# A two-layer graph block: who makes row block 0 fp8, which row block opens the tail, and a last row block in halves

**Trace summary.** How to read it: one execution, slowest core, us unless ns; L and a number is a source line. 1 busy time by engine, 2 the same in 40 slices (tenths; PEclk the granted TensorE clock), 3 DMA queues, 4 the chain that set the end, 5 groups by cost and what they waited for, 6 DMA issues and landing times.

```text
span 976.1 us, 12433 instructions
## 1 busy us (share of the span) xinstructions
PE 925.2 (95%) x4354; PEld 432.3 (44%) x4354; DVE 732.9 (75%) x1248; ACT 623.2 (64%) x905; POOL 0.2 (0%) x4
## 2 busy tenths in 40 slices
PE   2779999999999999999999999999999989999996
PEld 0334443443444444444444444444444435444453
DVE  7878888999999988887979797987777333343453
ACT  6889999999798796959586877675847130000001
POOL 0000000000000000000000000000000000000000
PEclk9899999999999999999999999999999999999999
DMA  9999999999999998989898999898989240000001
GB/s 382 397 412 422 420 405 400 422 421 421 412 403 399 407 376 322 414 293 390 317 378 338 408 360 400 332 382 325 370 297 364 103 172 22 22 12 12 33 33 45
DMA packets 42545, 298.78 MB, mean 306 GB/s; under 512 B 4720, under 2 KB 4976, under 8 KB 7024
## 3 DMA queue, kind: packets, MB, share of 16 engines
q1 hardware_dynamic: 42480, 297.95, 76.9%
HBM read 293.73 MB, written 4.19 MB: 305 GB/s over the span
## 4 chain that ended last, share of the span: by engine, by line
PE 81%; DMA 8%; ACT 5%; DVE 4%; issue 2%; DVEq 0%; ACTq 0%; SPq 0%
PE bank_first L946 33%; PE bank_unit L983 20%; PE bank_both L953 18%; DMA adj_ring<-adj_dram 8%; ACT signs L480 3%; PE bank_unit L973 2%; PE bank_again L953 2%; PE bank_z L918 2%; PE bank_again L973 1%; PE bank_first L973 1%; DVE f_ring L650 1%; DVE f_ring L645 1%; DVE unpacked L605 1%; PE bank_first L918 1%; ACT acc L414 1%
## 5 line engine op out<-in xcount | busy, mean ns | idle before, releaser
L946 PE MATMUL bank_first<-f_ring,h_parts 128*128 128x512 fp8e4 x1944 | 502.4, 383 | 36.7 <-DVE h_parts L633 21.5
L645 DVE SCALAR_TENSOR_TENSOR f_ring<-adj_ring,columns 128x2048 fp8e4<-128x2048 f32 x140 | 318.4, 2288 | 35.3 <-PE bank_both L953 26.9
L946 PEld LDWEIGHTS bank_first<-f_ring,h_parts 128*128 128x128 f16 x1944 | 190.3, 99 | 271.3 <-DVE h_parts L633 27.1
L472 ACT ACTIVATE signs<-adj_ring 128x2048 uint8<-128x2048 uint32 x140 | 267.5, 1911 | 41.3 <-DMA adj_ring<-adj_dram 39.9
L480 ACT ACTIVATE signs<-adj_ring 128x1024 uint8<-128x1024 uint32 x232 | 259.9, 1128 | 12.6 <-DMA adj_ring<-adj_dram 10.2
L953 PE MATMUL bank_both<-f_ring,x_parts 128*128 128x512 fp8e4 x856 | 255.5, 380 | 0.0
L983 PE MATMUL bank_unit<-unpacked,x_parts 128*128 128x512 fp8e4 x992 | 221.7, 381 | 3.8 <-DVE x_parts L739 2.9
L650 DVE TENSOR_SCALAR f_ring<-adj_ring 128x2048 fp8e4<-128x2048 f32 x119 | 144.8, 1222 | 25.0 <-PE bank_both L953 14.4
L983 PEld LDWEIGHTS bank_unit<-unpacked,x_parts 128*128 128x128 f16 x992 | 97.3, 98 | 119.0 <-issue 3.7
L700 DVE TENSOR_SCALAR unpacked<-packed 128x128 uint32<-128x128 uint32 (+1 forms) x340 | 61.9, 255 | 92.0 <-PE bank_unit L983 92.0
L953 PEld LDWEIGHTS bank_both<-f_ring,x_parts 128*128 128x128 f16 x856 | 83.9, 98 | 101.7 <-issue 1.1
(11 more groups left out here) (67 smaller groups left out, 313.3 us busy)
## 6 DMA issues: line engine op xcount, KB each, us to landing
adj_ring<-adj_dram SPq DMA_DIRECT2D x266, 1024.0 KB, 7.9
x_parts<-adj_dram SPq DMA_DIRECT2D x6, 1024.0 KB, 24.5
acc<-x_dram SPq DMA_DIRECT2D x4, 1024.0 KB, 9.9
adj_ring<-x_dram SPq DMA_DIRECT2D x1, 4096.0 KB, 12.9
out_dram<-adj_ring SPq DMA_DIRECT2D x16, 256.0 KB, 2.0
w_sb<-w_dram SPq DMA_DIRECT2D x1, 64.0 KB, 20.3
b_sb<-b_dram SPq DMA_DIRECT2D x1, 64.0 KB, 22.7
```

The lines of the kernel that those rows point to most:

```text
L472: nc.scalar.activation(signs[:, SCALAR_TOOK[i] % 2, :], words, ACT.Sign, accum_out=filled_direct[:, k:k + 1]).then_inc(scalar_took, 1)
L645: nc.vector.scalar_tensor_tensor(out=to, in0=word, scalar=1.0, in1=code.broadcast_to([P, CHUNK]), op0=ALU.is_equal, op1=ALU.mult, saturate ...
L946: last = nc.tensor.matmul(bank_first[v.row % 2][:, :], part[:, v.c * TPC + t, :], adj_tile, start=i == FIRST_OF[v.row] and t == 0 and part ...
```

**Timings so far.**

| | before |
|---|---|
| time, median of 3 runs (lowest to highest) | 978.56 us (978.07 to 979.21) |
| the profiled execution's own time | 978.23 us |
| its span in the profile | 976.1 us |
| TensorE matmul busy | 925.2 us (95%) |
| VectorE busy | 732.9 us (75%) |
| ScalarE busy | 623.2 us (64%) |
| read from HBM | 293.73 MB |

**Task.**

```python
h = jnp.maximum(_layernorm(x, axis=-1), 0.0)     # x: 8192 x 128
neigh1 = adj @ h                                 # adj: 8192 x 8192, zeros and ones, fp32 in memory
x1 = jax.nn.swish(neigh1 @ W + b)                # W: 128 x 128
neigh2 = adj @ x1
x2 = jax.nn.swish(neigh2 @ W + b)
return x + x2
```

**Change tried.** VectorE takes every chunk of row block 0; before, ScalarE made chunks 9, 11 and 13 fp8 between its high parts. Two low parts move to other places in VectorE's list, and ScalarE's Silu stands behind its last high part. The tail begins with row block 5 (five groups left, in units of two, two and one) in place of row block 2 (four groups left, two units). The last row block of the tail (13) goes through sum, product, bias, swish, residual and store in two halves, with a bank of PSUM for each.

```diff
-MADE_BY_SCALAR = (9, 11, 13)
...
-LOW_AFTER = {0: (0,), 3: (1, 2), 4: (3,), 6: (4,), 8: (5,), 10: (6,), 13: (7,)}
-
-TAIL_ROWS = (2, 3, 4, 5, 6, 7, 1, 8, 14, 9, 0, 10, 11, 12, 15, 13)
+LOW_AFTER = {0: (0,), 3: (1, 2), 4: (3,), 6: (4,), 8: (5,), 11: (6,), 12: (7,)}
+
+TAIL_ROWS = (5, 2, 3, 4, 6, 7, 1, 8, 14, 9, 0, 10, 11, 12, 15, 13)
...
+        HALVES = [slice(k * NB // 2, (k + 1) * NB // 2) for k in range(2)]
+        LAST_Z = bank_first
...
             for t, (rb, _) in enumerate(TAIL_ITEMS):
+                if t == RB - 1:
+                    for k in range(2):
+                        sp.wait_ge(residual_added, t + 1 + k)
+                        sp.dma_start(half_tiles(out_v, rb, k), half_tiles(x_all, rb, k)).then_inc(out_stored, 16)
+                    continue
...
-            def make_f8(i):
-
-                sc.wait_ge(visit_used, USED[i] - F8_SLOTS)
-
-                sc.wait_ge(pack_steps, PACK_STEP[INDEX[0, 1, "pack"], 4] + 1)
-                sc.wait_ge(chunk_loaded[LOAD_SLOT[i]], LOADED[i])
-                nc.scalar.activation(f8ring[:, F8_SLOT[i], :], loaded(i), ACT.Copy, scale=ONE8,
-                                     saturate=False).then_inc(scalar_took, 1)
...
                     high_part_and_root(v.c // 2 + 1)
+                    if v.c // 2 + 2 == LN_PIECES:
+
+                        nc.scalar.activation(found[:, 3:4], eps[:, :], ACT.Silu)
...
-                if BY_SCALAR[i]:
-                    make_f8(i)
-                    if v.c == MADE_BY_SCALAR[-1]:
-
-                        nc.scalar.activation(found[:, 3:4], eps[:, :], ACT.Silu)
-                elif COUNTED[i]:
+                if COUNTED[i]:
                     count(i)
...
             for t in range(RB):
+                if t == RB - 1:
+                    for k, half in enumerate(HALVES):
+                        sc.wait_ge(z_biased, RB + t + 1 + k)
+                        part = act_t[t % 2][:, half]
+                        nc.scalar.activation(part, part, ACT.Silu).then_inc(act_done, 1)
+                    continue
...
-                if v.kind != "count" and not BY_SCALAR[i]:
+                if v.kind != "count":
                     take(i)
...
                 ve.wait_ge(z_summed, RB + t - 1)
+                if t == RB - 1:
+                    for half in HALVES:
+                        nc.vector.scalar_tensor_tensor(out=neigh_t[t % 2][:, half], in0=bank_unit[t % 2][:, half],
+                                                       scalar=UNSCALE, in1=acc[:, row, half],
+                                                       op0=ALU.mult, op1=ALU.add).then_inc(tail_summed, 1)
+                    return
...
-            tail_bias(RB - 1)
-            residual(RB - 1)
+            last = RB - 1
+            ve.wait_ge(residual_added, last - 1)
+            for k, half in enumerate(HALVES):
+                ve.wait_ge(z_summed, RB + last + 1 + k)
+                nc.vector.tensor_tensor(as_tiles(act_t[last % 2][:, half]), as_tiles(LAST_Z[k][:, half]),
+                                        b_sb[:, None, :].broadcast_to([P, TPB // 2, U]), ALU.add)\
+                  .then_inc(z_biased, 1)
+            for k, half in enumerate(HALVES):
+                ve.wait_ge(act_done, RB + last + 1 + k)
+                to = half_tiles(x_all, TAIL_ITEMS[last][0], k)
+                nc.vector.tensor_tensor(to, as_tiles(act_t[last % 2][:, half]), to, ALU.add)\
+                  .then_inc(residual_added, 1)
...
-            tail_z(RB - 1)
+            pe.wait_ge(z_biased, 2 * RB - 2)
+            for k in range(2):
+                pe.wait_ge(tail_summed, RB + k)
+                for t in range(k * TPB // 2, (k + 1) * TPB // 2):
+                    last = nc.tensor.matmul(LAST_Z[k][:, t * U:(t + 1) * U], neigh_t[(RB - 1) % 2][:, t * P:(t + 1) * P],
+                                            w_sb[:, :], start=True, stop=True)
+                last.then_inc(z_summed, 1)
```

More of the change, by code:

```diff
@@ L132, in running @@
     return out
-BY_SCALAR = [v.row == 0 and v.kind == "first" and v.c in MADE_BY_SCALAR for v in VISITS]
 COUNTED = [v.row > 0 and v.kind != "first" or v.kind in ("again", "count") for v in VISITS]
-VECTOR_TOOK = running(v.kind != "count" and not a for v, a in zip(VISITS, BY_SCALAR))
-SCALAR_TOOK = running(a or counted for a, counted in zip(BY_SCALAR, COUNTED))
-USED = running(v.kind != "count" for v in VISITS)
+VECTOR_TOOK = running(v.kind != "count" for v in VISITS)
+SCALAR_TOOK = running(COUNTED)
+USED = VECTOR_TOOK
 F8_SLOT = [(u - 1) % F8_SLOTS for u in USED]
@@ L165 @@
                                            if v.kind in ("lone", "both", "side", "again"))}
-TAKES = [i for i, v in enumerate(VISITS) if v.kind != "count" and not BY_SCALAR[i]]
+TAKES = [i for i, v in enumerate(VISITS) if v.kind != "count"]
 TAKE_AFTER = {i: j for i, j in zip(TAKES, TAKES[1:])}
@@ L332, in tiles, with half_tiles @@
             return buf[:, bass.ds(rb * TPB, TPB), :]
+        HALVES = [slice(k * NB // 2, (k + 1) * NB // 2) for k in range(2)]
+        LAST_Z = bank_first
+        def half_tiles(buf, rb, k):
+            return buf[:, rb * TPB + k * TPB // 2:rb * TPB + (k + 1) * TPB // 2, :]
         def as_tiles(buf):
@@ L373, in _ @@
             for t, (rb, _) in enumerate(TAIL_ITEMS):
+                if t == RB - 1:
[3 more added lines that the diff above has]
+                    continue
                 sp.wait_ge(residual_added, t + 1)
                 sp.dma_start(tiles(out_v, rb), tiles(x_all, rb)).then_inc(out_stored, 16)
-            sp.wait_ge(out_stored, 16 * RB)
+            sp.wait_ge(out_stored, 16 * (RB + 1))
             sp.wait_ge(flag_ready, 1)
@@ L937, in rounds @@
                     pe.wait_ge(both_taken, v.row - 2)
[L938 to L941, removed]
+                pe.wait_ge(vector_took, VECTOR_TOOK[i])
                 for t in range(TPC):
```

**Forecast.** Three places, each with its own bound: loads at row block 0, VectorE's checks at the tail's start, VectorE waiting for ScalarE at the end. 978.56 - 0.9 + 1.3 - 0.4 = 978.6 us, shaded to 978.2, range 976.4 to 979.6.

**Outcome.** Run time stayed within half a per cent, down by 0.25%.

| | before | after |
|---|---|---|
| time, median of 20 runs each (lowest to highest) | 978.99 us (976.87 to 980.59) | 976.52 us (974.94 to 978.82) |
| ratio after / before, 95% interval | | 0.9975 (0.9968 to 0.9981) |
| the profiled execution's own time | 978.23 us | 976.61 us |
| its span | 976.1 us | 974.8 us |
| TensorE / VectorE / ScalarE busy | 925.2 / 732.9 / 623.2 us | 923.0 / 736.7 / 617.9 us |

The kernel is faster by 0.25%, 2.4 us by the ratio. The forecast was 0.4 us (978.2 from 978.56). The median lies 0.1 us inside the forecast range, but 0.25% is outside the 0.2% that was given a chance of 0.73; this is the outcome that was given 0.18. Differences in us are worked out from the ratios throughout; the two medians beside a ratio can differ by more or less.

What follows compares the result with a forecast made beforehand.

Steps and rivals of the forecast that it cites:

- the forecast range: Whole kernel: predicted time 978.2 us, with a range of 976.4 to 979.6 us.
- the 0.2% that was given a chance of 0.73: Whole kernel: time within 0.2% of before, chance 0.73; faster was given 0.18 and slower 0.09.
- the products behind the last block would bring x1 forward by 1.5 us: End of row block 0: only the last block's 8 products follow its conversion; x1's first product comes 1.5 us earlier.
- 0.9 us of this would be kept: After row block 0: loads near saturation until about 234 us lose part of the early gain; 0.9 us kept.
- The range of 0 to 1.3 us: Range given for the early gain kept from the end of row block 0, around 0.9 us.
- +1.3 us net: Start of the tail: the wait moves behind the checks and the slow clock is exposed; net 1.3 us slower.
- the forecast's 1.9: Start of the tail: 32 products at the slow clock take 8.77 us instead of 6.9, exposing 1.9 us.
- the halves save 0.4 us: End: halves of the last row block remove half of VectorE's 0.70 us wait for ScalarE, -0.4 us.
- the sum: Whole kernel: 978.56 - 0.9 + 1.3 - 0.4 = 978.6 us, so the gains about cancel.
- the first term: End of row block 0: the early gain kept, 0.9 us faster.
- the last at 0.4: End of the kernel: bias, swish and residual of the last row block in halves, 0.4 us faster.
- The path to the other side: Start of tail keeps full clock through the new wait, early gain kept whole: 976.3 us; no separate chance given.

**Why the prediction was nearly right, and where it was short.**

The main cause of the measured gain is the early part of the change: VectorE turns all of row block 0 into fp8. With that and nothing else changed, the kernel took 0.9983 of the time before (0.9974 to 0.9993), 1.7 us less. The last row block in halves alone gave 0.9986 (0.9975 to 0.9998), 1.4 us less, and the new order of the tail alone 1.0013 (1.0001 to 1.0025), 1.3 us more. The three sum to -1.8 us; together they measured -2.4 us, 0.9975 (0.9968 to 0.9981), the same within these intervals. The halves measured nearly as much as the early part, but the traces show only 0.41 us of theirs.

*That the products behind the last block would bring x1 forward by 1.5 us, of which VectorE can use 1.26: right.* x1's first step on VectorE started 1.33 us earlier (61.11 against 62.44 us), 1.25 in the mean of four kernels with blocks 9 and 11 moved to VectorE against four without. What made TensorE wait was ScalarE's list: the last two high parts stood behind blocks 9 and 11, with a wait of 3.65 us for block 9's load and 3.80 us of converting, and block 13 stood behind the last of them, at 53.12 us. With only blocks 9 and 11 moved, ScalarE made block 13 at 50.75 us, the time was 0.9987 of before (0.9979 to 0.9996), and x1's first step came as early (60.91 us).

*That 0.9 us of this would be kept, since loads near saturation take part of it back: too small by the measured time, about right in the traces.* TensorE went on 0.83 us earlier behind its wait near 233 us, 0.66 in the mean of the same four against four. A likely reason that so much is kept, which no run tests by itself, is that the transfer rate dips where ScalarE frees slots late, and with the early part that dip is shallower: from 140 to 150 us the rate was 365, 376, 379 and 376 GB/s in the kernels without it and 389, 411, 388 and 394 in those with it. Windows from 140 to 150 us, before and after (the last number is GB/s, one fence each):

```profile
140.00:150.00 10.00, 10.00 (x52) 5.13 (x51) 8.65 (x14) 10.00 (x19) 0.00 (x0) 1.00 0.96 365
```

```profile
140.00:150.00 10.00, 10.00 (x52) 5.13 (x51) 9.02 (x16) 9.97 (x19) 0.00 (x0) 1.00 0.98 389
```

At the tail's first product the four and four are 1.02 us apart, about half of it from a stretch at half clock near 234 us that three of the four without the early part had and one of the four with it. Where the rest of the 1.7 us is, no trace shows. The interval reaches down to 0.7 us, so it may be less than it looks. The range of 0 to 1.3 us given for this term holds what the traces show, but not the 1.7.

*That the new order moves TensorE's wait behind VectorE's checks of the counts and uncovers the half clock, +1.3 us net: right, and the time of the order alone is 1.3 us too.* Before, TensorE waited 2.90 us for x1 and then 0.93 us for the third unit, and the half clock after the first wait was hidden by the second. That it cost nothing is shown by the kernel with the halves alone, whose 32 products after the first wait ran at full clock:

```profile
771.54 7.07 PE L1016 MATMUL bank_unit<-unpacked,x_parts 128*128 128x512 fp8e4 x32
...
782.40 7.08 PE L1016 MATMUL bank_unit<-unpacked,x_parts 128*128 128x512 fp8e4 x32 [2.90 <-DVE x_parts L756]
...
792.13 8.15 PE L1016 MATMUL bank_unit<-unpacked,x_parts 128*128 128x512 fp8e4 x37 [2.64 <-DVE unpacked L717]
```

They took 7.08 us instead of 8.77, the second wait grew to 2.64 us, and TensorE resumed 792.13 - 771.54 = 20.59 us after the tail's first product, against 20.57 before. (The loss before was thus 1.7 us; the forecast's 1.9 came from 6.9 us where the rows have 7.07.) After, TensorE waited 5.19 us once, resumed 0.51 us sooner after the tail's start, and lost 2.4 us in the products behind, with the order alone 1.4: by the traces a net 1.9 and 0.9 us. With the checks moved behind the next unpackings, the kernel after ran 112 products without a gap and took 0.9916 of the time before (0.9901 to 0.9931).

*That the halves save 0.4 us: right in the trace, where 0.41 us go between the last two residuals each time; alone the kernel measured 1.4 us less.* Its interval (0.2 to 2.4 us) holds 0.4. Part is likely to be chance, as those executions had a higher mean granted clock (0.9936 against 0.9923) and the halves act only at the end. The smaller last store may add to the gain, but SyncE's wait for it lay between 1.9 and 4.1 us with a whole store and between 1.3 and 3.2 us with two, so this stays open. The Trainium skill, DMA: Bandwidth & Descriptors, section "Anatomy of one DMA", puts the time of a transfer issued by GpSimd as a fixed cost of about 2 us plus a part by its size. These stores are issued by SyncE; the ones of 256 KB landed after 2.0 us in the median and the two of 128 KB after 1.8, 2.7 and 2.7 in the three traces that have them, so no gain by the smaller size shows.

The step that fell short is the sum: it let the early gain and the tail's loss cancel, since the first term was put at 0.9 us where it measured 1.7, and the last at 0.4 where it measured 1.4. The intervals of both (0.7 to 2.5 and 0.2 to 2.4 us) hold the forecast values, so how far each was wrong stays open. That the measured median still lies in the forecast range is partly luck: the kernel before took 978.56 us in the median of 3 and 978.99 in that of 20, and 0.9975 of 978.56 would be 976.1, below the range's 976.4. The path to the other side that was named (full clock through the new wait, 976.3 us) has nearly the measured time, but not its reason: in the profiled execution the clock did fall.

**What to carry to other kernels.**

When an engine makes two kinds of things in one list, look at what the second kind waits for behind the first: here ScalarE's high parts stood behind a load and two conversions that they did not need, and moving those two was enough. Before taking a wait away, find the gate that stands behind it, here checks that had no hurry in the same engine's list; with those moved as well, the change was worth 8.2 us instead of 2.4. And a stretch at half clock that a later gate hides costs nothing until the gate moves in front of it.

**What the runs showed of the hardware.**

The same instructions with nearly the same waits met the half clock in some executions only. After TensorE's wait near 233 us (1.6 to 2.5 us long) a stretch at 1.2 GHz followed in four of eight traces. Before and after, the products behind that wait and x1's next product at line `bank_z`, one fence each:

```profile
234.37 1.01 PE L946 MATMUL bank_first<-f_ring,h_parts 128*128 128x512 fp8e4 x2 [2.31 <-DVE f_ring L645]
...
258.50 1.05 PE L918 MATMUL bank_z<-w_sb,neigh 128*128 128x128 f32 x8
```

```profile
233.54 0.59 PE L963 MATMUL bank_first<-f_ring,h_parts 128*128 128x512 fp8e4 x2 [2.33 <-DVE f_ring L649]
...
256.62 1.05 PE L938 MATMUL bank_z<-w_sb,neigh 128*128 128x128 f32 x8
```

From the one to the other it took 24.13 us in each of the four traces with the stretch and 23.07 or 23.08 in the four without, so it cost about 1 us. After the wait of 2.90 us for x1 the half clock followed in three of five, and after the one of 5.2 us in both. So about 1 us of the difference between the two profiles shown here comes from a stretch that either kind of kernel can have. The Trainium skill, TensorE: Matmul & The Clock Gate, Part 1, says that the number of matmuls at the lower clock at a kernel's start differs between runs of one kernel. The traces agree in kind: behind the 5.2 us wait, 32 products took 9.51 us in the kernel after and 8.46 in the one with the order alone, which has the same tail but for its end.
